# Scores of two cross attentions contracted over 32 rows per four heads, with the key mask added by a one-row product

## The edit

Each score product contracts only the 32 partitions of its four heads. In the masked attention the mask of a half's two products is added first, for both, by products of one row of ones with one row of the mask, on the first partition of the same 32; the two score products follow. A tile of ones is added, set by GpSimd at the start.

```diff
-ZEROS, SPREAD, KEYS = 1, 2, 3
+ZEROS, SPREAD, KEYS, ONES = 1, 2, 3, 4
...
         pool.memset(c.keys[:], 0.0).then_inc(c.cleared, 1)
+        pool.memset(c.ones16[:, :], 1.0).then_inc(c.cleared, 1)
...
             pe.wait_ge(c.prepared, KEY_BIAS)
+            pe.wait_ge(c.cleared, ONES)
         for q in groups_of(half):
-            out = score_banks(c)[:, q, :, :]
-            pe.matmul(out, c.ident16[:, :], c.key_bias[:, j, :].unsqueeze(1).broadcast_to([P, HC, SC]), start=True, stop=False)
-            last = pe.matmul(out, c.xT[:, j * P:(j + 1) * P], c.keys[:, j, q * HC:(q + 1) * HC, :], start=False, stop=True)
+            row = slice(q * QF, q * QF + 1)
+            pe.matmul(score_banks(c)[:, q, :, :], c.ones16[row, :],
+                      c.key_bias[row, j, :].unsqueeze(1).broadcast_to([1, HC, SC]), start=True, stop=False)
+        for q in groups_of(half):
+            rows = slice(q * QF, (q + 1) * QF)
+            last = pe.matmul(score_banks(c)[:, q, :, :], c.xT[rows, j * P:(j + 1) * P],
+                             c.keys[rows, j, q * HC:(q + 1) * HC, :], start=False, stop=True)
         last.then_inc(self.scores_done, 1)
...
             h = half * XH // 2 + q * HC
-            last = pe.matmul(self.score_banks(j, half)[:, q, :, :], self.qT[:, j * P:(j + 1) * P], c.keys[:, j, h:h + HC, :],
-                             start=True, stop=True)
+            rows = slice(h * XD, (h + HC) * XD)
+            last = pe.matmul(self.score_banks(j, half)[:, q, :, :], self.qT[rows, j * P:(j + 1) * P],
+                             c.keys[rows, j, h:h + HC, :], start=True, stop=True)
...
+    c.ones16 = c.sb("ones16", [P, P], BF16)
```

## The computation

```python
# layer 0: tempered cross attention; the statistics of qk set a temperature per head
qk = jnp.einsum('bhqd,bhkd->bhqk', Q, K)
scores = qk / math.sqrt(dk)
...
attn = jax.nn.softmax(qk / (2.0 * t), axis=-1)

# layer 1: cross attention with a key mask
energy = jnp.einsum('nqhd,nkhd->nhqk', q, k)
energy = jnp.where(mask == 0, jnp.float32(-1e+20), energy)
attn = jax.nn.softmax(energy / SCALE, axis=3)
```

## Baseline

| what | before |
|---|---|
| time, median of 3 runs | 301.54 us (301.51 to 301.78) |
| profiled execution, its own time | 301.67 us |
| span of its slowest core (core 6) | 299.7 us |
| spans of the eight cores | 293.5 to 299.7 us |
| TensorE matmul (PE) busy | 246.9 us (82%), 1494 instructions |
| TensorE weight load (PEld) busy | 152.4 us (51%), 1510 |
| VectorE (DVE) busy | 217.0 us (72%), 393 |
| ScalarE (ACT) busy | 140.8 us (47%), 252 |
| GpSimd (POOL) busy | 118.4 us (40%), 114 |

### Its profile

One profiled execution on the slowest core, in us unless ns is written; L12 is line 12 of the kernel. 1 busy time (PEld: TensorE's weight loads), 2 busy tenths in 40 slices (PEclk: granted clock), 3 DMA queues, 4 the chain that ended last, 5 costly groups with the idle time before them and its releaser, 6 DMA issues. The chain is left out here.

```text
span 299.7 us, 4306 instructions; the slowest of 8 cores (293.5 to 299.7 us)
## 1 busy us (share of the span) xinstructions
PE 246.9 (82%) x1494; PEld 152.4 (51%) x1510; DVE 217.0 (72%) x393; ACT 140.8 (47%) x252; POOL 118.4 (40%) x114
## 2 busy tenths in 40 slices
PE   6999999787775759899995568659888997889992
PEld 3687978566532348645531224223354776434462
DVE  0576878686899595646629999999976887556654
ACT  1365656444483576326166834337101656354430
POOL 9022232323483461322213777667723421231331
PEclk9999999999999977969996699999999999999997
DMA  6997000000000000000006900000000000000001
GB/s 156 296 326 242 11 3 0 2 0 0 1 2 0 0 1 2 2 1 1 0 7 214 326 20 3 13 5 0 2 1 0 0 2 2 0 1 1 2 0 35
DMA packets 5285, 12.61 MB, mean 42 GB/s; under 512 B 1664, under 2 KB 3328, under 8 KB 4624
## 3 DMA queue, kind: packets, MB, share of 16 engines
q1 hardware_dynamic: 5264, 12.34, 13.4%
HBM read 11.73 MB, written 0.29 MB: 40 GB/s over the span
## 5 line engine op out<-in xcount | busy, mean ns | idle before, releaser
L1509 POOL TENSOR_TENSOR m_state<-m_state,m_c_wide 128x512 f32<-128x512 f32 x30 | 37.5, 1274 | 14.9 <-DVE m_state L1760 14.9
L1760 DVE TENSOR_TENSOR_SCAN m_state<-m_decay,psum 128x1024 f32<-128x1024 f32 x16 | 36.6, 2286 | 1.4
L259 POOL TENSOR_TENSOR probs<-probs,row_inv 128x512 f32<-128x512 f32 x16 | 16.6, 1046 | 46.2 <-DVE row_inv L496 46.2
L1587 PE MATMUL psum<-m_state,w_constants 128*128 128x512 f32 x64 | 30.4, 597 | 1.0 <-DVE m_state L1509 0.5
L1657 ACT ACTIVATE m_decay<-m_delta,m_minus_a 128x508 f32<-128x508 f32 x32 | 20.9, 708 | 21.1 <-DVE m_state L1760 18.4
L101 POOL TENSOR_TENSOR rstd<-var_eps,minus_half 128x1 f32<-128x1 f32 (+1 forms) x18 | 11.0, 612 | 44.6 <-DVE var_eps L94 44.6
L1573 PE MATMUL psum<-m_parts,part_rows 128*128 128x512 bf16 x30 | 10.3, 432 | 18.0 <-DVE m_state L1760 14.6
L66 PE MATMUL psum<-zeros 128*128 128x512 bf16 x81 | 22.3, 402 | 3.4 <-POOL zeros L251 1.3
L940 PE MATMUL psum<-w_constants,x_probs 128*77 128x128 f32 x128 | 19.2, 298 | 4.7 <-ACT x_probsT L1039 3.1
L940 PEld LDWEIGHTS psum<-w_constants,x_probs 128*77 128x77 f32 x128 | 16.0, 162 | 7.9 <-ACT x_probsT L1039 4.0
L1039 ACT ACTIVATE x_probsT<-psum 77x512 f32<-77x512 f32 x32 | 17.2, 588 | 5.7 <-PE psum L940 5.7
(11 more groups left out here) (267 smaller groups left out, 584.8 us busy)
## 6 DMA issues: line engine op xcount, KB each, us to landing
m_c_wide<-m_c_scratch SPq DMA_DIRECT2D x4, 1024.0 KB, 11.6
w_gated<-in_gated SPq DMA_DIRECT2D x1, 1936.0 KB, 20.4
w_mamba<-in_mamba SPq DMA_DIRECT2D x1, 1013.0 KB, 15.1
w_cross<-in_cross SPq DMA_DIRECT2D x1, 519.5 KB, 9.2
w_experts<-in_experts SPq DMA_DIRECT2D x1, 516.0 KB, 13.5
w_queries<-in_queries SPq DMA_DIRECT2D x2, 256.0 KB, 5.1
w_keys<-in_keys SPq DMA_DIRECT2D x2, 256.0 KB, 5.5
w_values<-in_values SPq DMA_DIRECT2D x1, 512.0 KB, 8.0
```

The lines of the kernel that those rows point to most:

```text
L259: pool.tensor_tensor(probs[:, q % 4, :, :], probs[:, q % 4, :, :], row_inv[:, q % 4, :].unsqueeze(2).broadcast_to([P, 4, P]), ALU.mult).th ...
L1509: engine.tensor_tensor(state[:, k % R, i, :], state[:, k % R, i, :], c_wide[:, n, :], ALU.mult).then_inc(done, 1)
L1587: last = pe.matmul(sum_bank[k % TD][:, :], c.w["ident"][:, :], state[:, k % R, i, :], start=False, stop=(k >= U - TD and i == 1))
L1760: dve.tensor_tensor_scan(state[:, k % R, :, :].rearrange("p i c -> p (i c)"), decay[:, k % R, :, :].rearrange("p i c -> p (i c)"), drive_b ...
```

## Timing with the edit

The kernel now needs 2.9% more time.

The kernel became slower: 311.1 us in the median against 301.78 us before, with a ratio of 1.0288 (95% interval 1.0253 to 1.0322). The ratio leaves out three slow runs, one of the kernel before (309.41 us) and two of the change (315.26 and 317.37 us), which the medians over five runs each include. The profiled execution took 309.84 us, with a span of 307.7 us on its slowest core (core 6).

A forecast was written before the change was run, and what follows sets the result against it. TensorE was taken to bound the masked attention: 1.5 us from six halves and about 0.2 from the first, capped by VectorE's idle time, plus 0 to 0.3 tempered, summed to about 1.4 us saved: 300.1 us, between 299.0 and 301.4.

The forecast's parts named there:

- TensorE limits the masked attention, so quicker scores there move the end: Masked attention, 240 to 247 us: TensorE busy in all 7.00 us, so a quicker score half moves the end until VectorE never idles.
- Products on different groups of 32 partitions overlap: a half falls from 1.30 to 0.75 us, and 0.3 us are lost in changing shape: Masked attention's score halves: overlapped mask products 0.13 us, score passes 0.52, stagger 0.1; with shape changes 1.05 us, 0.25 less.
- About 1.5 us saved in the stage, capped by VectorE: Masked attention: six of eight halves give 1.5 us, the first about 0.2 earlier; VectorE's idle time, about 1.5 us, caps it.
- The tempered attention brings 0 to 0.3 us, as VectorE fills it: Tempered attention: VectorE is busy 12.93 of 14 us, so quicker scores bring 0 to 0.3 us.
- The step that failed: Masked attention: halves priced from the old kernel's record times, 1.30 us falling to 1.05 us; no change of clock was priced.
- The only way named to a slower kernel was 32-row products that do not overlap, 303.8 us: Score halves: without overlap each pays 0.3 us for emptying on top of 1.30, ending about 303.8 us; chance of slower 0.10.

## Looking back

### Why the prediction was wrong

The main cause of the measured time is TensorE's clock: in the masked attention it fell from 2.4 to 1.2 GHz 2.5 to 4.8 us into the stage and stayed there, on all eight cores of the profiled execution, for 17 to 34 us. The stage took 35.0 to 41.6 us in place of 30.8, which is the whole loss from 301.78 to 311.1 us: with the masked attention alone put back to full rows the kernel took 300.61 us.

The forecast was 300.1 us, between 299.0 and 301.4. Its steps:

- **TensorE limits the masked attention, so quicker scores there move the end.** Right, both ways: the stage moved the end when the clock fell, and, as told below, when its scores were quicker at full clock. With the masked attention alone put back, the ratio to before is 0.9986 (0.9948 to 1.0024); with the tempered attention alone put back the kernel still took 310.11 us.
- **Products on different groups of 32 partitions overlap: a half falls from 1.30 to 0.75 us, and 0.3 us are lost in changing shape.** Right in kind and near in size. With the products of every half done three times over, the repeats start 0.66 us apart. A half with the four transposes that follow went from 2.19 to 1.79 us where the clock held, 0.40 less where 0.25 was forecast; what is left for the two changes of shape is 0.24 us (2.19 - 1.30 = 0.89 for the transposes, and 1.79 - 0.89 - 0.66 = 0.24). The Trainium skill ("TensorE: Matmul & The Clock Gate", section "Why this matters for your kernels") says that products on few rows gain nothing singly and run side by side when they lie in different row groups; the trace agrees, with 0.65 us for one group on full rows, 1.30 us for two, and 0.66 us for two on 32 rows.
- **About 1.5 us saved in the stage, capped by VectorE.** The gain was there, a little larger, where the clock held: with six full-size products of zeros behind the first sequence's scores the stage took 28.8 us in place of 30.8 and the kernel 298.71 us, a ratio of 0.9933 (0.9903 to 0.9963). The working was less sure than its sum: six of the eight halves were to save 0.25 us each, but VectorE waited for scores in only four of the eight before (core 6), and each half saved more.
- **The tempered attention brings 0 to 0.3 us, as VectorE fills it.** Right as far as it can be measured (the kernel with the ratio of 0.9986 has the change in the tempered attention alone).
- **The step that failed: every price was taken at the granted clock of 1.00 that the windows before show, as if it were a property of the stage and not of the work in it.** The change took the score and mask products on all 128 rows out of the stage. With it, TensorE starts the second half 0.54 us after the first and then waits 1.24 us for VectorE, where it waited 0.47 us before, and the clock falls to 0.50, at which four score records span 1.23 us in place of 0.68.
- **The only way named to a slower kernel was 32-row products that do not overlap, 303.8 us.** They did overlap; the clock, which the prediction never priced, was the way.

Why the clock fell, and why it stayed down, the runs tell apart in part.

It stayed down, as far as the runs show, for want of full-row score products. With score products of about the same length on all 128 rows (half the columns, no mask) TensorE waited as long in the same place (1.14 us), and the kernel took 298.73 us: on six of eight cores the clock did not fall in the stage, on two it fell and was back within about 3 us. With the 32-row scores it stayed down for 17 to 34 us, with TensorE's records filling nearly every window. With the mask added on full rows again and only the scores on 32, it fell on four of eight cores, for 17 to 38 us, and the kernel took 313.45 us. But 32-row products do not press the clock down by themselves. On core 6 of the change it stayed at 1.2 GHz for 13 us after the last of them, while transposes and other products ran that had run at 2.4 GHz before the change; and with the wait filled by full-size products of zeros, the same 32-row products ran at 2.4 GHz to the end of the stage on all eight cores. What the change left in the stage mostly kept the level that it found.

What brings the clock down is less clear. With the 32-row products done three times over, and a wait of 0.70 us in place of 1.24, it fell on six of eight cores, and the kernel took 324.46 us; with full-row products behind a wait of 1.14 us it fell on two; with the kernel before, and its wait of 0.47 us, on none in this stage. So the wait and the kind of product both seem to have a part, and no run separates them. What decides from core to core, and what brings the clock back in the end, was not found.

The Trainium skill puts it that "the default state is throttled, and activity releases the throttle" ("TensorE: Matmul & The Clock Gate", "Part 1: The HAM clock gate"). Read as busy time in the records this does not hold here: from 230 to 232 us of the profiled execution TensorE was busy in 2.00 of 2.00 us at 1.2 GHz, and the clock came back only at 262 us. The measurement decides.

### What to carry to other kernels

When products on all rows are replaced by products on 32 rows, price the stage at both levels of the clock, since a TensorE that is busy in the records can still sit at 1.2 GHz; here that was 2 us to win against 9 us to lose. Look at the first place where the quicker engine will wait for another, and fill it with full-size products: six of them, 1.4 us long where TensorE had waited 1.24 us, turned a ratio of 1.0288 to the kernel before into one of 0.9933. The granted clock in a window of the old kernel belongs to the old work, and a time that is the slowest of eight cores needs the clock to hold on all of them.

### What the runs showed of the hardware

- Both levels of the clock last under the same program: with the scores on 32 rows and the mask on full rows, the stage took 29.6 us on each of four cores and up to 45.0 us on another, though the program is the same on all of them.
- The work that a stage is left with can keep either level: behind the last score product the same transposes and products ran at a granted clock of 1.00 in the kernel before (core 6, 246 to 258 us) and at 0.50 in the kernel after (core 6, 250 to 258 us).
- Halves on different groups of 32 rows seem to overlap too: the mask products of the first two halves start 0.54 us apart, where repeats of a half on the same two groups start 0.66 us apart; the second half lies on the other two groups.
